# Second-layer bias of the edge gates: written to PSUM by ScalarE, not added by bias matmuls

**Profile.** How to read it: one execution, slowest core, us unless ns; L and a number is a source line. 1 busy time by engine, 2 the same in 40 slices (tenths; PEclk the granted TensorE clock), 3 DMA queues, 4 the chain that set the end, 5 groups by cost and what they waited for, 6 DMA issues and landing times. The chain is left out here.

```text
span 2164.4 us, 47219 instructions
## 1 busy us (share of the span) xinstructions
PE 1896.6 (88%) x13486; PEld 1483.8 (69%) x13486; DVE 1162.7 (54%) x2993; ACT 819.9 (38%) x1783; POOL 700.5 (32%) x642
## 2 busy tenths in 40 slices
PE   2899999999999779635666689999999999999977
PEld 1677777777777567422222268888888888888864
DVE  7477777777777743429999943233222232332211
ACT  3455555555555423312233333333331333333201
POOL 4677777777777321346620000000000000000000
PEclk7899999999999889766789999999999999999988
DMA  6433433333333110321200010000011000000026
GB/s 166 106 108 104 108 106 107 106 106 108 107 106 106 45 17 2 79 56 48 71 24 0 0 31 1 2 1 1 2 31 49 13 1 2 1 1 2 10 51 154
DMA packets 170443, 115.90 MB, mean 54 GB/s; under 512 B 100908, under 2 KB 156150, under 8 KB 170318
## 3 DMA queue, kind: packets, MB, share of 16 engines
q1 hardware_dynamic: 142386, 51.98, 10.4%
q0 software_dynamic: 23936, 58.31, 9.6%
q10 hardware_dynamic: 4006, 4.03, 0.7%
HBM read 93.43 MB, written 21.23 MB: 53 GB/s over the span
## 5 line engine op out<-in xcount | busy, mean ns | idle before, releaser
L1286 PE MATMUL ps_term<-term,counts 125*128 125x256 f16 x7500 | 821.5, 273 | 11.9 <-DVEq L1318 11.9
L1286 PEld LDWEIGHTS ps_term<-term,counts 125*128 125x128 f16 x7500 | 734.4, 98 | 99.0 <-issue 11.8
L573 POOL DMA_INDIRECT hg<-h_nodes,src_of x440 | 524.5, 1192 | 161.8 <-issue 119.2
L594 PE MATMUL psG<-w,hid 128*128 128x256 f32 x1760 | 416.2, 379 | 0.0
L594 PEld LDWEIGHTS psG<-w,hid 128*128 128x128 f32 x1760 | 326.5, 190 | 51.7 <-issue 0.3
L1326 DVE SCALAR_TENSOR_TENSOR val<-ps_term,inv_deg,low_sum 125x128 f32<-125x128 f32 x300 | 105.2, 351 | 451.6 <-ACT low_sum L1298 430.3
L1091 PE MATMUL ps_count<-hot_key,hot_part 128*128 128x325 f16 x1000 | 188.3, 336 | 124.1 <-DVE hot_key L1155 123.4
L1091 PEld LDWEIGHTS ps_count<-hot_key,hot_part 128*128 128x128 f16 x1000 | 72.3, 106 | 240.0 <-DVE hot_key L1155 189.0
L1298 ACT ACTIVATE low_sum<-ps_term,inv_deg 125x128 f32<-125x128 f32 x300 | 110.1, 367 | 267.0 <-PE ps_term L1286 266.7
L685 DVE TENSOR_TENSOR sums<-sums,psA 125x257 f32 x440 | 184.4, 419 | 47.6 <-DVE sums L685 38.4
L712 DVE SCALAR_TENSOR_TENSOR msg<-gate,hg 128x1024 f32<-128x1024 f32 x110 | 136.0, 1237 | 121.5 <-ACT gate L664 121.5
(11 more groups left out here) (222 smaller groups left out, 1506.6 us busy)
## 6 DMA issues: line engine op xcount, KB each, us to landing
attr_tile<-in_edge_attr SPq DMA_DIRECT2D x440, 32.0 KB
hg<-h_nodes,src_of POOLq DMA_INDIRECT x440
x<-in_x SPq DMA_DIRECT2D x5, 560.0 KB
h_nodes<-h SPq DMA_DIRECT2D x5, 560.0 KB
x_nodes<-x SPq DMA_DIRECT2D x1, 2800.0 KB
y_nodes<-y ACTq DMA_DIRECT2D x5, 560.0 KB
ys<-y_nodes SPq DMA_DIRECT2D x10, 280.0 KB
y_scaled<-ys SPq DMA_DIRECT2D x10, 280.0 KB
```

The costliest lines, as they stand in the source:

```text
L573: pool.indirect_dma_start(out=hg[:, n % DEEP, j % NW, :], out_offset=None, in_=h_dram[:, :], in_offset=bass.IndirectOffsetOnAxis(ap=t.src_ ...
L594: last = nc.tensor.matmul(psG[:, j, :], hid[:, g.slot, j % 2, m, j // 2 * WIN:(j // 2 + 1) * WIN], w2[:, m, :], start=False, stop=(j % 2 = ...
L1286: last = nc.tensor.matmul(ps[m % SL][:, 0:2 * HALF], t.counts[0:P, n * N_NODES + k * P:n * N_NODES + k * P + 128], term[odd][:, k, :], sta ...
```

**Starting point.**

| what | value |
|---|---|
| median of 3 runs | 2169.12 us |
| the profiled execution's own time | 2166.05 us |
| its span | 2164.4 us |
| TensorE busy over the span | 1896.6 us (88%) |
| ScalarE busy over the span | 819.9 us (38%) |
| VectorE busy over the span | 1162.7 us (54%) |
| tanh of a turn, 110 of them | 112.7 us, 1024 ns each |

**Reference program.**

```python
gate = jax.nn.sigmoid(jax.nn.silu(rbf @ W1 + b1) @ W2 + b2)   # per edge: 64 -> 256 -> 256
msg = gate * h[src]
aggr = jax.ops.segment_sum(msg, dst, num_segments=h.shape[0])
```

**Change tried.** The bias goes into one tile that is the same in all 128 partitions, by one broadcast load, in place of three rows that were split into bf16 parts. The two bias matmuls of each turn are gone. After the tanh of a turn ScalarE waits for it, and copies the bias over all of `psG` in one instruction; TensorE waits for that copy and adds its products to it (`start=False`). Four matmuls at the start of the stage open the banks once.

```diff
-            for r in range(3):
-                act.dma_start(t.b2r[r:r + 1, :], b2.rearrange("(o n) -> o n", o=1)).then_inc(w_in, 16)
+            act.dma_start(t.b2_all[:, :], b2.partition_broadcast(128)).then_inc(w_in, 16)
...
         def _(pe):
             bank_free = (0, 2 - NW, 3 - NW, 1)
 
+            for j in range(NW):
+                last = nc.tensor.matmul(psG[:, j, :], t.ident[:, :], w2[:, 0, :], start=(j % 2 == 0), stop=(j % 2 == 1), skip_group_check=True)
+            last.then_inc(opened, 1)
...
                 if g is not None:
-                    if isinstance(g.n, int) and g.n == 0:
-                        pe.wait_ge(b_split, 1)
                     pe.wait_ge(hid_ready, g.n + 1)
-                    need(pe, gate_ready, g.n)
-                    for half in range(2):
-                        nc.tensor.matmul(psG[:, 2 * half:2 * half + 2, :].rearrange("p j d -> p (j d)"), t.ones_h[:, :],
-                                         b2p[:, :, :].rearrange("p j d -> p (j d)"), start=True, stop=False)
+                    pe.wait_ge(seeded, g.n + 1)
                     down(g, (0, 1))
...
         def _(act):
             act.preload_act_table(ACT.Silu)
+
+            def seed(a, b):
+                nc.scalar.copy(psG[:, a:b, :], t.b2_all[:, :].rearrange("p (o d) -> p o d", o=1).to_broadcast([128, b - a, D])
+                               ).then_inc(seeded, 1)
+
+            act.wait_ge(opened, 1)
+            seed(0, NW)
...
                     nc.scalar.activation(gate[:, :, :], psG[:, :, :], ACT.Tanh, scale=0.5).then_inc(gate_ready, 1)
+                    act.wait_ge(gate_ready, g.n + 1)
+                    seed(0, NW)
...
-            split_row(nc, link, t, b2s, t.b2r, b2w)
-            for j in range(2):
-                v.tensor_copy(b2p[0:3, j, :], b2s[:, :]).then_inc(chain, 1)
-            dve.wait_ge(chain, link.n + 2)
-            dve.sem_inc(b_split, 1)
```

**Estimate beforehand.** The one-copy psG ring was to bound the message stage: 4.09 us to the tanh, 1.02 tanh, about 1.04 copy plus hand-overs, about 6.6 against 6.15 us; some 0.45 us over 108 turns adds 49 us: 2218 us, range 2198 to 2245.

**After the run.** The kernel now needs 1.2% more time.

The kernel after takes 2194.94 us (median of 4 runs, 2189.31 to 2197.94), the kernel before 2167.86 us (4 runs): a ratio of 1.0123, 95% interval 1.0099 to 1.0147. The change makes the kernel 27 us slower.

What follows compares the result with a forecast made beforehand.

Steps and rivals of the forecast that it cites:

- a resource with one copy makes a ring: Message stage: psG has one copy, so a bias copy between tanh and next products lengthens the ring through it.
- the limit moves from TensorE's queue to that ring: Message stage: TensorE, busy 100.00 of 100 us before, would idle some 0.9 us per turn; the psG ring sets the stage.
- The ring: psG from first product to next turn's first product: about 6.6 us against 6.15, range 6.42 to 6.85 us.
- ScalarE has room for the copy: Message stage: ScalarE, busy 57 us of 100 before, can take the copy beside its other work.
- the price of the copy itself: ScalarE's bias copy of 1024 elements into psG: about 1.04 us, sized by the tanh and by msg_hi's 1059 ns.
- ScalarE's wait for its own result: Between tanh and bias copy: 0.05 to 0.2 us, sized by VectorE's 0.21 wait and its start 0.24 after a tanh.
- the release of TensorE by the copy's end: Between the bias copy and the next turn's products: 0.1 to 0.2 us to release TensorE.
- TensorE's weight load: Before the first product of the next turn, after TensorE's release: about 0.2 us.
- first product to the tanh's start: First stretch of the psG ring: 4.09 us (202.59 to 206.68), filled by TensorE with products and messages, so nothing shrinks.
- this case at 50 us: If TensorE stayed the limit: removing two bias matmuls saves 0.45 us of each turn, 50 us over 110 turns.

**Why the prediction was right in direction and wrong in size.**

The cause. The kernel is slower because the bias copy stands in series with the tanh and the next turn's products on the one copy of `psG`, the PSUM tile of the gates' second layer. The turn grows from 6.154 to 6.386 us, which over 110 turns is 25.5 of the 27 us lost. By the starts of its instructions TensorE gains the 0.45 us of the two bias matmuls in a turn and loses 0.68 us: after the hidden layer's first matmul it goes on only 1.67 us later (207.41 to 209.08), and not 1.07 us later as before (207.23 to 208.30), and the first product, whose weights are now loaded in the open, is 0.08 us longer. The profile counts 0.53 us of each turn as a wait for ScalarE's copy. Three runs show that it is the place of the copy and not ScalarE's time. With the same copy written to a tile that nobody reads (the bias then left out of the gates), the kernel took 2138.15 us, 29 us less than the kernel before. With such a copy added to the kernel before, it took 2167.59 against 2167.32 us. With the copy cut to half its width (the bias left out for the other half), the copy became 427 ns shorter and the turn 426 ns, and the kernel took 2147.05 us.

Right: the step that a resource with one copy makes a ring, and that the limit moves from TensorE's queue to that ring. The ring was read from the kernel before: from the first product to the tanh TensorE is never idle, so nothing on that stretch could shrink, and the copy was paid whole. Also right: ScalarE has room for the copy, and the price of the copy itself, put at 1.04 us from the tanh (1.02) and the message half (1.06); it measured 1.017.

Wrong: the small terms at the seams (ScalarE's wait for its own result, the release of TensorE by the copy's end, TensorE's weight load), which the sum put at 0.35 to 0.6 us together and which measured 0.26. The ring was put at about 6.6 us and measured 6.39, less than the 6.50 us that the smallest value of every term gives. These are its terms, read in the turn from 202.69 to 209.08 of the kernel after:

| term | predicted, us | measured, us |
|---|---|---|
| first product to the tanh's start | 4.09 | 4.17 |
| tanh | 1.02 | 1.02 |
| ScalarE's wait for its own tanh | 0.05 to 0.2 | 0.04 (207.88 to 207.92) |
| copy | 1.04 | 1.02 |
| release of TensorE and weight load, up to the product's start | 0.3 to 0.4 | 0.14 (208.94 to 209.08) |

By the middles of the ranges the hand-overs were 0.3 us too long in a turn, and the stretch to the tanh 0.08 us too short: 0.23 us net with the copy's 0.02. The forecast rounded its sum to about 6.6 us, 0.21 us above the measured ring, and 0.21 us over its 108 turns is the miss of 23 us.

One term that was too large is the weight load, put at about 0.2 us; the prediction names no row for it, nor for the 0.1 to 0.2 us of the release. In the kernel before the load of the first product's weights begins 0.2 us ahead of the product itself, but these rows of its timeline show that this is no length on the path (the first product of that turn begins at 208.74):

```profile
207.23 1.14 PE L618 MATMUL psH<-rT,w 64*128 64x256 f32 x8
...
208.30 0.60 PE L628 MATMUL psG<-b2p,ones_h 128*128 128x512 bf16 x2
...
208.53 1.70 PEld L594 LDWEIGHTS psG<-w,hid 128*128 128x128 f32 x8
```

The load begins at 208.53, while TensorE is still at the two bias matmuls, which hold its queue for 0.44 us from 208.30; so the load ran beside them and delayed nothing that the rows show. In the kernel after, with an idle TensorE, the load's row begins at 209.05 and the product's at 209.08, 0.03 us apart. The rest of its price stands in the length of that first product: it reads 455 ns where the median is 379, which is the 0.08 us that the stretch to the tanh gained. So, as these rows read, the load costs about 0.11 us in this place and not 0.2, and the release before it another 0.11 us (208.94 to 209.05), near the low end of its range.

Another is the wait of ScalarE for its own result, put at 0.05 to 0.2 us. It was sized by VectorE's wait for itself (0.21 us idle between two additions) and by a start of VectorE 0.24 us after a tanh (207.94). ScalarE's copy started 0.04 us after the end of the tanh's row. The seam of another engine did not give the price of this one, and one row did not give the price even of its own pair: in the kernel before VectorE starts 0.03 and 0.24 us after the tanh in alternate turns (201.58 after a tanh from 200.53 to 201.55, then 207.94), and no run shows why.

The copy came out at 1.017 us into PSUM, and between 512 and 1024 elements the copies here differ by 427 ns, 0.834 ns per element. The Trainium skill ("ScalarE: Activation LUTs", section "What ACT_TABLE_LOAD costs") gives an ACTIVATE with immediate scale and bias as 186 ns and 0.833 ns per element, an estimate of 1.04 us for 1024 elements. For these copies the traces agree, to within 0.02 us.

What the change could have given shows with tanh and copy each cut in two: 2129.34 us, 38 us less than the kernel before. The first half is then ready 2.1 us before TensorE asks for it, the ring no longer sets the turn, and TensorE's queue does, busy 100.00 of 100 us. The prediction put this case at 50 us, the 0.45 us of the bias matmuls over 110 turns. The turn falls by 0.34 us only, from 6.154 to 5.81, because the weight load that had run beside the bias matmuls is now in the open: the first product of a turn reads 483 ns in place of 379. The turn is 6.154 - 0.44 + 0.10 = 5.81 us, and 0.34 us over 110 turns is the 38 us. No run moves the weight load alone; that it makes the row longer is read from the rows and from this sum.

**What to carry to other kernels.**

Before work moves from the busiest engine to an idle one, follow the buffer that both touch: if it has one copy, add up the ring through it (write, read, refill, write again) and compare that with the period, because an instruction inside the ring costs its whole length however idle its engine is. If the ring is longer, cut the buffer's work in pieces so that one piece is refilled while the other is in use. Size the seams from the same pair of engines and from more than one turn, and take from a row only what the next instruction really waited for: a load that ran beside a busy queue does not show its cost on the path. Ask also what the removed instructions hid: here 0.45 us of matmuls taken away gave back 0.34 us, since 0.10 us of weight load came to light behind them.

**What the runs showed of the hardware that was not expected.**

- A ScalarE instruction that waits for the one before it began 0.04 us after the end of that one's row (207.88 to 207.92 in the kernel after), while VectorE, waiting for itself, left 0.21 us. A ScalarE instruction that had nothing left to wait for began before its forerunner's row ended: the attribute copy starts at 208.87, the bias copy ends at 208.94.
- The same copy of 1024 elements took ScalarE 1017 ns into PSUM and 1045 ns into SBUF. The Trainium skill ("ScalarE: Activation LUTs", section "Step-by-step: what each stage is for") says that ScalarE writes PSUM faster than SBUF; the traces agree, by 28 ns here.
- After an idle stretch the weight load and its product begin 0.03 us apart in the records, and the product's row is 455 ns in place of 379. With tanh and copy in halves TensorE has no idle stretch there and the bias has been ready for 2.1 us, yet load and product begin together (212.13) and the product's row is 483 ns. Either way the load costs 0.10 to 0.11 us that it did not cost beside the bias matmuls.
- A gather of GpSimd takes 0.95 us in the median, but those that lie over VectorE's message are longer: with the copy written to the unused tile, rows of 1.30 and 1.83 us (from 207.58 and 213.19) both end 0.8 us after the message does (208.07 and 214.20). So a GpSimd that is at its gathers throughout need not be the limit: with the half copy too its idle time is all its own issue (122.8 us before 403 gathers), and there the ring sets the turn. Why these gathers stretch no run tests.
